# Moving the Newton steps of a row scale, the order of a weight's quantisation and a table load in an eight-core two-block transformer kernel

## The chip, the cores and the metric

One Trainium2 chip, 8 cores, one program on all of them. Each core works on one of the 8 sequences and on no data of another core. The metric is the device time of the slowest core in microseconds (us); lower is better.

## The reference, cut to what matters

Four stages with residual connections, on x of 8 x 128 x 256:

```
x = x + tanh(g) * attention0(layernorm(x), ctx, ctx)      # 32 query heads over 8 key heads of width 8
x = x + tanh(g) * ffn0(layernorm(x))                      # everything quantised, see below
x = x + tanh(g) * attention1(layernorm(x), ctx)           # 16 heads, latent keys, rope, 6 weight tensors
x = x + tanh(g) * ffn1(layernorm(x))                      # 4-bit weights plus low-rank parts

def ffn0(x):                                              # H, I = 256, 704
    xq, w1q, w2q = quant(x), quant(w_gate_up), quant(w_down)
    gate, up = split(xq @ w1q.T)
    return quant(silu(gate) * up) @ w2q.T
def quant(v): scale = max(max|v| over the row / 127, 1e-8); return clip(round(v / scale)) * scale
```

## The kernel before, in words

A core holds its 128 rows of x on the 128 partitions. The instruction streams of the engines are written out by hand, one list per engine in program order, tied by semaphores; the change touches the first 40 us, which are attention0 and ffn0. Loads are all issued by SyncE, in one fixed order.

attention0 (0 to 20 us): VectorE normalises x into `xh1` and splits it into bf16 parts in two halves (`sq_ready`), TensorE makes the scores of four key pairs (`scores0`), VectorE takes their maxima (`maximum0`), TensorE brings the negated maxima across (`shifts0`, copied out at L535 and L761), recomputes the scores in transposed form (`scores0T`), ScalarE takes exponentials, and TensorE forms the values and outputs. TensorE has matmuls on unused data between (`keep_warm`, 256 wide, and single ones 128 wide); five of them, on ones, open its list.

ffn0 needs: w1 (1408 rows of 256 in 11 tiles) with row scales; GpSimd multiplies tiles by the inverse scale and adds a large constant that rounds (L420), TensorE transposes them, ScalarE copies them to `W1T`. The row scales are brought to a `w1s_b` row in three parts (`w1s_ready` 1 to 3, ScalarE L557). x1, the input of ffn0, comes from VectorE; its normalisation needs an inverse root: GpSimd takes `pow` (L440) and one Newton step follows (L442 and L444, GpSimd), giving `y1`, and `y1_e`, `y1_q` (L446, L447), two multiples of it. VectorE waits for `y1_e` (L789), scales and rounds x1 (`xqm`, L790), TensorE transposes it (`xqT`) and makes gate and up. w2 (256 rows of 704, in two halves of 128) is quantised by GpSimd behind all this: L451 the inverse scale, L452 the scale, L454 the multiplication; between the halves it casts `lu_b` (126 x 1024) to bf16 (L457), which the low-rank part of ffn1 needs first at VectorE's L817. VectorE takes the maxima of w2's second half in two pieces (L791, L797), the last of them behind `xqT`.

Then VectorE multiplies gate and up by their scales (L803, L805), ScalarE takes Silu (L588; its function table is loaded by a one-element Silu at L570), VectorE forms the product `hm` (L808), its row maximum (L706) and the rounded `hqm` (L811, two pieces), TensorE transposes `hqm` and multiplies by w2. TensorE's own order here is: gate and up, `down_weights(0)` (transposes of w2, waits for `w2q_ready` 2), `keys1`, `down_scales0`, `down_weights(1)`, `(2)`, transposes of `hqm`, matmuls with w2.

Of the kernel before, what the change touches and what calls it, by code (L numbers as in the profile page):

```python
# [6 lines left out]
ALU = mybir.AluOpType  # L7
# [78 lines left out]
def stacked_ffn_attention_kernel(nc, x, ctx_kv, consts, shift_masks, expand, g_xattn, g_ffn, w1, w2, wkr, wqr, wqr_t, wo_t, kckv, wq_t, kcq, rope_q,  # L86
                                 up_a, up_b, dn_a, dn_b, b_up, b_dn, upq_t, dnq_t, scales, out):
    with ExitStack() as stack:
# [3 lines left out]
        def sem(name):  # L92
            return stack.enter_context(nc.semaphore(name))
# [127 lines left out]

        warm_set, newton = sem("warm_set"), sem("newton")
        w1_scaled, w1q_ready = sem("w1_scaled"), sem("w1q_ready")
# [139 lines left out]
        def _(pool):  # L363
# [73 lines left out]

            pool.wait_ge(ln_ve, 2)
            y0, half, a, y1, y1_e, y1_q = (rv[1][:, i:i + 1] for i in (1, 2, 3, 4, 5, 6))
            gp.tensor_tensor(y0, rv[1][:, 0:1], neghalf[:], ALU.pow).then_inc(newton, 1)  # L440
            pool.wait_ge(newton, 2)
            gp.tensor_scalar(a, y0, y0, half, ALU.mult, ALU.mult).then_inc(newton, 1)  # L442
            pool.wait_ge(newton, 3)
            gp.tensor_scalar(y1, a, 1.5, y0, ALU.add, ALU.mult).then_inc(newton, 1)  # L444
            pool.wait_ge(newton, 4)
            gp.tensor_scalar(y1_e, y1, 1.0 / QEPS, None, ALU.mult).then_inc(ln_pow, 1)  # L446
            gp.tensor_scalar(y1_q, y1, 1.0 / QMAX, None, ALU.mult).then_inc(newton, 1)  # L447

            for i in range(2):
                pool.wait_ge(w2_scaled, i + 1)  # L450
                gp.tensor_scalar(w2c[:, 2, i:i + 1], w2c[:, 2, i:i + 1], QMAX, 1.0 / QEPS, ALU.mult, ALU.min).then_inc(w2_inverse, 1)  # L451
                gp.tensor_scalar(w2c[:, 1, i:i + 1], w2c[:, 0, i:i + 1], 1.0 / QMAX, QEPS, ALU.mult, ALU.max)  # L452
                pool.wait_ge(w2_inverse, i + 1)
                gp.tensor_scalar(w2_in[:, i, :], w2_in[:, i, :], w2c[:, 2, i:i + 1], MAGIC, ALU.mult, ALU.add).then_inc(w2q_ready, 1)  # L454
                if i == 0:
                    pool.wait_ge(l_lu, 16 * NLU)
                    gp.tensor_copy(lu_part[:], lu_b[:]).then_inc(lu_part_ready, 1)  # L457
            power(2)
# [25 lines left out]
        def _(act):  # L484
# [69 lines left out]
            def gate_up_scales(g):  # L554
                a, b = g * 512, min(g * 512 + 512, FO)
                act.wait_ge(w1s_full, g + 1)
                sc.copy(w1s_b[:, a:b], scale_bank[g][:, 0:b - a]).then_inc(w1s_ready, 1)  # L557
# [9 lines left out]
            gate_up_scales(0)  # L567
            gate_up_scales(1)
            act.wait_ge(pool_setup, 7)
            sc.activation(junk[:, 0:1], junk[:, 1:2], ACT.Silu)  # L570
            gate_up_scales(2)

# [101 lines left out]
        def _(dve):  # L674
# [3 lines left out]
            def link(ins):  # L678

                linked[0] += 1  # L680
                ins.then_inc(dve_link, 1)
                dve.wait_ge(dve_link, linked[0])
# [5 lines left out]
            def variance_eps(n):  # L688
                v.tensor_scalar(rv[n][:, 0:1], mv[n][:, 1:2], LN_EPS, None, ALU.add).then_inc(ln_ve, 1)  # L689
                half = v.tensor_scalar(rv[n][:, 2:3], mv[n][:, 1:2], LN_EPS, -0.5, ALU.add, ALU.mult)  # L690
                if n == 1:
                    half.then_inc(newton, 1)
                else:
                    link(half)

# [26 lines left out]
            of = x0[:].rearrange("p (k e g d) -> p e k g d", k=KP, e=2, g=G)  # L722
            y1 = inverse_root(0)
            for r in range(SH):
                kr = slice(r * KP // SH, (r + 1) * KP // SH)
                v.tensor_scalar(to[:, 0, kr], of[:, 0, kr], mv[0][:, 0:1], y1, ALU.subtract, ALU.mult)
                link(v.tensor_scalar(to[:, 1, kr], of[:, 1, kr], mv[0][:, 0:1], y1, ALU.subtract, ALU.mult))
                h = slice(r * HQ // SH, (r + 1) * HQ // SH)
                qv = Sq[:, h, 0:KROWS].rearrange("p h (a d) -> p h a d", d=HD)
                n = HQ // SH  # L730
                link(v.tensor_copy(qv[:, :, 0:3, :], xh1[:, h].unsqueeze(2).broadcast_to([P, n, 3, HD])))
                link(v.tensor_tensor(rq1[:, h], xh1[:, h], qv[:, :, 0, :], ALU.subtract))
                link(v.tensor_copy(qv[:, :, 3:5, :], rq1[:, h].unsqueeze(2).broadcast_to([P, n, 2, HD])))
                link(v.tensor_tensor(rq2[:, h], rq1[:, h], qv[:, :, 3, :], ALU.subtract))
                v.tensor_copy(qv[:, :, 5, :], rq2[:, h]).then_inc(sq_ready, 1)
# [22 lines left out]
            v.tensor_reduce(w1c[:, 0, 0:1], w1_in[:, 0:1, :], X, ALU.max, apply_absolute_value=True)  # L758

            dve.wait_ge(shiftT_full, 2)  # L760
            v.tensor_copy(shifts[:, 1], shiftT[1]).then_inc(shifts_ready, 1)  # L761

            link(v.tensor_reduce(w1c[:, 0, 1:2], w1_in[:, 1:2, :], X, ALU.max, apply_absolute_value=True))
            inverse_maxima(w1c, *WPARTS[0], w1_scaled)
# [22 lines left out]
            link(v.reciprocal(qx[:, 2:3], qx[:, 0:1]))  # L787
            dve.wait_ge(ln_pow, 2)
            link(v.tensor_scalar(qx[:, 2:3], qx[:, 2:3], QMAX, rv[1][:, 5:6], ALU.mult, ALU.min))  # L789
            v.tensor_scalar(xqm[:], xh2[:], qx[:, 2:3], MAGIC, ALU.mult, ALU.add).then_inc(xq_ready, 1)  # L790
            link(v.tensor_reduce(w2_rows[:, 1, FI:FI + 1], w2_rows[:, 1, 0:FI // 2], X, ALU.max, apply_absolute_value=True))  # L791
            for c in range(DC):
                dve.wait_ge(xqT_full, c + 1)
                v.tensor_scalar(xqT[:, c, :], xqT_bank[c], MAGIC, None, ALU.subtract).then_inc(xqT_ready, 1)
            dve.wait_ge(newton, 5)
            v.tensor_scalar(qx[:, 1:2], qx[:, 0:1], rv[1][:, 6:7], QEPS, ALU.mult, ALU.max)
            link(v.tensor_reduce(w2c[:, 0, 1:2], w2_rows[:, 1, FI // 2:FI + 1], X, ALU.max, apply_absolute_value=True))  # L797
            v.reciprocal(w2c[:, 2, 1:2], w2c[:, 0, 1:2]).then_inc(w2_scaled, 1)

            dve.wait_ge(w1s_ready, 3)  # L800
            for i, (a, b) in enumerate(GPARTS):
                dve.wait_ge(gate_full, i + 1)
                v.scalar_tensor_tensor(gs[:, a:b], gate_at[i], qx[:, 1:2], w1s_b[:, a:b], ALU.mult, ALU.mult).then_inc(gs_ready, 1)  # L803
            dve.wait_ge(up_full, 2)
            v.scalar_tensor_tensor(us, PA[1][:, 0:FI], qx[:, 1:2], w1s_b[:, FI:FO], ALU.mult, ALU.mult).then_inc(us_ready, 1)  # L805
            dve.wait_ge(silu_ready, 2)
# [152 lines left out]
        def _(pe):  # L959
# [22 lines left out]
            pe.wait_ge(warm_set, 1)  # L982
            for _ in range(5):
                mm(bank[7][:, 0:D], at0[:, 0:P], at0[:])
# [16 lines left out]
            queries0(0)  # L1001
            mm(bank[7][:, 0:P], x0[:, 0:P], x0[:, 0:P])

# [63 lines left out]
            scores0(3)  # L1067
            keep_warm(1, bank[5])
            pe.wait_ge(sm_cast, 1)
# [64 lines left out]
            def down_scales0():  # L1134
                pe.wait_ge(w2q_ready, 2)
                pe.wait_ge(w1s_ready, 3)
                for oc in range(2):
                    ins = mm(w2s_bank[:, oc * P:(oc + 1) * P], w2c[:, 1, oc:oc + 1].broadcast_to([P, P]), ident)
                ins.then_inc(w2s_full, 1)
# [387 lines left out]
```

## Time and profile before

| | us |
|---|---|
| runs | 95.34, 98.87, 98.84 |
| median | 98.84 |
| the profiled execution, its own time | 94.91 |
| its span on the slowest core (core 4) | 93.1 |
| spans of the eight cores | 91.5 to 93.1 |
| TensorE, VectorE, ScalarE, GpSimd busy on core 4 | 82.6, 60.2, 46.9, 32.8 |

The own time is 1.8 us above the span: what lies around the first and the last instruction. Times in the rows are us from the span's start on the core named.

### The profile page before, as it was taken

How to read it: one execution, taken by the hardware profiler on the slowest of the kernel's cores; microseconds unless marked ns; L12 is line 12 of the kernel's file. 1: busy time of each engine (PE TensorE's matmuls, PEld its weight loads, DVE VectorE, ACT ScalarE, POOL GpSimd, SP SyncE). 2: the span in 40 equal slices, each digit the busy share in tenths (PEclk: the TensorE clock that was granted, in tenths of full speed). 3: DMA queues.
4: the chain of work that ended last, by engine and by line, in shares of the span. 5: the costliest groups of instructions: out<-in, count | busy, mean ns of one | idle time of the engine just before them, and what ended most of it. 6: DMA issues, size and time to landing. Idle time of an engine off the chain costs nothing.

```text
span 93.1 us, 1850 instructions; the slowest of 8 cores (91.5 to 93.1 us)
## 1 busy us (share of the span) xinstructions
PE 82.6 (89%) x670; PEld 61.1 (66%) x671; DVE 60.2 (65%) x158; ACT 46.9 (50%) x128; POOL 32.8 (35%) x73
## 2 busy tenths in 40 slices
PE   4966798989973999799999899999899999899990
PEld 4834454348831895388597688997786557778890
DVE  1389998999598937961266973986796961770011
ACT  5017417996895267888711136098469541206100
POOL 6294700788887000050005575527760000200000
PEclk9999999999999589999999999999999999999999
DMA  2698978999999999999963000000000000000001
GB/s 48 92 192 216 329 197 280 300 276 268 400 361 317 351 298 257 218 290 376 201 204 131 0 0 0 0 0 7 0 0 0 0 0 0 7 0 0 0 26 34
DMA packets 5397, 13.21 MB, mean 142 GB/s; under 512 B 1390, under 2 KB 2478, under 8 KB 5004
## 3 DMA queue, kind: packets, MB, share of 16 engines
q1 hardware_dynamic: 5388, 13.10, 48.5%
q8 instruction: 5, 0.08, 0.4%
q14 instruction: 4, 0.03, 0.1%
HBM read 12.97 MB, written 0.13 MB: 141 GB/s over the span
## 4 chain that ended last, share of the span: by engine, by line
PE 47%; POOL 17%; issue 16%; DVE 12%; ACT 3%; DMA 2%; POOLq 1%; DVEq 0%
PE PB L961 27%; PE PA L961 16%; POOL arena L420 5%; DMA x<-in_x 2%; POOL w_rows L454 2%; ACT N L507 2%; DVE arena L845 1%; DVE arena L847 1%; PE PB L964 1%; PE PA L964 1%; POOL arena L466 1%; DVE arena L886 1%; ACT arena L499 1%; POOL arena L478 1%; POOL lu_part L457 1%
## 5 line engine op out<-in xcount | busy, mean ns | idle before, releaser
L466 POOL TENSOR_TENSOR arena<-arena 96x512 f32<-96x512 f32 x7 | 8.9, 1265 | 9.9 <-DVE arena L847 9.8
L369 POOL TENSOR_TENSOR rv<-rv,neghalf 128x1 f32<-128x1 f32 x3 | 1.7, 565 | 23.5 <-DVE rv L689 23.5
L845 DVE TENSOR_TENSOR arena<-PB,rope_s 96x512 f32<-96x512 f32 x8 | 5.5, 686 | 5.8 <-PE PB L961 5.8
L961 PE MATMUL PA<-xT,wq_s 128*128 128x128 f32 x64 | 9.0, 283 | 0.0
L961 PE MATMUL PB<-arena,kcq_s 128*96 128x128 f32 x64 | 8.6, 277 | 0.0
L961 PEld LDWEIGHTS PA<-xT,wq_s 128*128 128x128 f32 x64 | 7.8, 191 | 1.1 <-issue 0.7
L961 PEld LDWEIGHTS PB<-arena,kcq_s 128*96 128x96 f32 x64 | 7.3, 163 | 0.7 <-issue 0.6
L619 ACT ACTIVATE arena<-PA,nm,rv 128x128 f32<-128x128 f32 x10 | 4.5, 459 | 3.4 <-DVE nm L866 3.3
L964 PE MATMUL PA<-cst,arena 128*128 128x128 f32 x42 | 6.1, 280 | 0.0
L847 DVE TENSOR_TENSOR arena<-PB,rope_s 96x256 f32<-96x256 f32 x16 | 5.9, 410 | 0.0
L961 PE MATMUL PB<-at 128*128 128x256 f32 x10 | 4.6, 650 | 1.2 <-DVE at L717 1.2
L964 PEld LDWEIGHTS PA<-cst,arena 128*128 128x128 f32 x42 | 4.6, 141 | 1.6 <-ACT arena L525 0.8
L961 PE MATMUL PA<-arena 48*128 48x128 bf16 (+2 forms) x72 | 4.4, 236 | 1.4 <-ACT arena L499 0.5
L609 ACT COPY arena<-PA 128x256 f32<-128x256 f32 x8 | 3.0, 371 | 4.8 <-PE PA L961 4.7
L886 DVE SCALAR_TENSOR_TENSOR arena<-arena,PB 128x512 f32<-128x512 int32 x4 | 2.6, 680 | 3.6 <-PE PB L961 3.6
L956 DVE SCALAR_TENSOR_TENSOR yo<-PB,rv,xb 128x128 f32<-128x128 f32 x2 | 0.7, 350 | 6.4 <-PE PB L961 6.4
L518 ACT ACTIVATE arena<-PA 128x1024 f32<-128x1024 f32 x4 | 4.0, 1023 | 1.7 <-PE PA L961 1.7
L961 PEld LDWEIGHTS PA<-arena 48*128 48x128 bf16 (+1 forms) x72 | 2.3, 93 | 3.7 <-issue 2.0
L741 DVE TENSOR_REDUCE mx<-PA 128x8 f32<-128x1024 f32 x4 | 4.7, 1216 | 0.0
L961 PE MATMUL PB<-x 128*128 128x256 f32 (+1 forms) x16 | 4.6, 370 | 0.0
L961 PEld LDWEIGHTS PB<-at 128*128 128x128 f32 x10 | 3.2, 332 | 1.9 <-DVE at L717 1.2
L420 POOL TENSOR_SCALAR arena<-arena,w1c 128x256 f32<-128x256 f32 x9 | 4.2, 486 | 0.3
(249 smaller groups left out, 203.6 us busy)
## 6 DMA issues: line engine op xcount, KB each, us to landing
wq_s<-in_wq_t SPq DMA_DIRECT2D x4, 512.0 KB, 16.7
kcq_s<-in_kcq SPq DMA_DIRECT2D x4, 384.0 KB, 19.6
wo_s<-in_wo_t SPq DMA_DIRECT2D x2, 512.0 KB, 11.7
wo_s<-in_wo_t SPq DMA_DIRECT2D x1, 1024.0 KB, 10.8
arena<-in_upq_t SPq DMA_DIRECT2D x1, 1024.0 KB, 16.4
arena<-in_dnq_t SPq DMA_DIRECT2D x1, 1024.0 KB, 16.9
arena<-in_w SPq DMA_DIRECT2D x1, 768.0 KB, 7.5
w_rows<-in_w SPq DMA_DIRECT2D x1, 704.0 KB, 10.8
```

The costliest lines, as they stand in the source:

```text
L420: gp.tensor_scalar(w1_in[:, k, :], w1_in[:, k, :], w1c[:, 2, k:k + 1], MAGIC, ALU.mult, ALU.add).then_inc(w1q_ready, 1)
L454: gp.tensor_scalar(w2_in[:, i, :], w2_in[:, i, :], w2c[:, 2, i:i + 1], MAGIC, ALU.mult, ALU.add).then_inc(w2q_ready, 1)
L466: gp.tensor_tensor(qr[n % QR_RING][0:HALF], qr[n % QR_RING][0:HALF], tt[n % TT_RING][0:HALF], ALU.add).then_inc(qr_ready[n], 1)
L518: sc.activation(PT[:, 2 * kp:2 * kp + 2, :].rearrange("p k c -> p (k c)"), PA[kp % 2][:], ACT.Exp, scale=SC0).then_inc(exp0_done, 1)
L609: sc.copy(qT[:, 2 * n:2 * n + 2, :], rope_stack(query_bank[n][:, 0:2 * P])).then_inc(ql_ready, 1)
L619: ins = sc.activation(P1[:, k, :], score_of(k), ACT.Exp, bias=nm1[:, k:k + 1], scale=rv[2][:, 4:5], accum_out=rs1[:, k:k + 1])
L741: v.tensor_reduce(mx0v[:, kp // PAIRS, :, kp % PAIRS, :], PA[kp % 2][:].rearrange("p (e g s) -> p e g s", e=2, s=P), X, ALU.max).then_inc( ...
L845: v.tensor_tensor(dst, q, cos.unsqueeze(1).broadcast_to([HALF, 2, 2 * P]), ALU.mult)
L847: ins = v.tensor_tensor(other[:, :, a * P:(a + 1) * P], q[:, :, (1 - a) * P:(2 - a) * P], rope_s[0:HALF, 1, a].unsqueeze(1).broadcast_to([ ...
L886: v.scalar_tensor_tensor(WU[:, at], upq[:, at], -7.5, ups_bank[b], ALU.add, ALU.mult).then_inc(up_dequant, 1)
L961: return nc.tensor.matmul(out_, lhsT, rhs, start=start, stop=stop, skip_group_check=True)
L964: return nc.tensor.transpose(out_, in_, ident)
```

## The change

The Newton step of ffn0's layernorm moves from GpSimd to VectorE: GpSimd keeps `pow` and makes one multiple of its result, VectorE does two small operations before L789 and a third before L796. GpSimd quantises both halves of w2 with nothing between; the scale of both halves in one instruction and the cast of `lu_b` come behind. ScalarE copies the third part of the scale row before it loads the Silu table, and VectorE waits for that part only ahead of the up product. VectorE normalises x in one piece per half head rather than in two, and takes the maximum of w1's second tile ahead of the copy of the second shift. Three matmuls on unused data change: one more at the start, one made wide, one made narrow. The first transposes of w1 stay behind the outputs of attention0.

```diff
-            pool.wait_ge(ln_ve, 2)
-            y0, half, a, y1, y1_e, y1_q = (rv[1][:, i:i + 1] for i in (1, 2, 3, 4, 5, 6))
-            gp.tensor_tensor(y0, rv[1][:, 0:1], neghalf[:], ALU.pow).then_inc(newton, 1)
-            pool.wait_ge(newton, 2)
-            gp.tensor_scalar(a, y0, y0, half, ALU.mult, ALU.mult).then_inc(newton, 1)
-            pool.wait_ge(newton, 3)
-            gp.tensor_scalar(y1, a, 1.5, y0, ALU.add, ALU.mult).then_inc(newton, 1)
-            pool.wait_ge(newton, 4)
-            gp.tensor_scalar(y1_e, y1, 1.0 / QEPS, None, ALU.mult).then_inc(ln_pow, 1)
-            gp.tensor_scalar(y1_q, y1, 1.0 / QMAX, None, ALU.mult).then_inc(newton, 1)
-
+            power(1)
+            pool.wait_ge(ln_pow, 2)
+            gp.tensor_scalar(rv[1][:, 5:6], rv[1][:, 1:2], 1.0 / QEPS, None, ALU.mult).then_inc(root_scaled, 1)
             for i in range(2):
                 pool.wait_ge(w2_scaled, i + 1)
                 gp.tensor_scalar(w2c[:, 2, i:i + 1], w2c[:, 2, i:i + 1], QMAX, 1.0 / QEPS, ALU.mult, ALU.min).then_inc(w2_inverse, 1)
-                gp.tensor_scalar(w2c[:, 1, i:i + 1], w2c[:, 0, i:i + 1], 1.0 / QMAX, QEPS, ALU.mult, ALU.max)
                 pool.wait_ge(w2_inverse, i + 1)
                 gp.tensor_scalar(w2_in[:, i, :], w2_in[:, i, :], w2c[:, 2, i:i + 1], MAGIC, ALU.mult, ALU.add).then_inc(w2q_ready, 1)
-                if i == 0:
-                    pool.wait_ge(l_lu, 16 * NLU)
-                    gp.tensor_copy(lu_part[:], lu_b[:]).then_inc(lu_part_ready, 1)
+            gp.tensor_scalar(w2c[:, 1], w2c[:, 0], 1.0 / QMAX, QEPS, ALU.mult, ALU.max).then_inc(w2_inverse, 1)
+            pool.wait_ge(l_lu, 16 * NLU)
+            gp.tensor_copy(lu_part[:], lu_b[:]).then_inc(lu_part_ready, 1)
             power(2)
@@ ScalarE
             gate_up_scales(0)
             gate_up_scales(1)
+            gate_up_scales(2)
             act.wait_ge(pool_setup, 7)
             sc.activation(junk[:, 0:1], junk[:, 1:2], ACT.Silu)
-            gate_up_scales(2)
@@ VectorE, variance_eps: n == 1 is linked like the others
-                if n == 1:
-                    half.then_inc(newton, 1)
-                else:
-                    link(half)
+                link(v.tensor_scalar(rv[n][:, 2:3], mv[n][:, 1:2], LN_EPS, -0.5, ALU.add, ALU.mult))
@@ VectorE
+            v.tensor_scalar(to[:, 0], of[:, 0], mv[0][:, 0:1], y1, ALU.subtract, ALU.mult)
+            link(v.tensor_scalar(to[:, 1], of[:, 1], mv[0][:, 0:1], y1, ALU.subtract, ALU.mult))
             for r in range(SH):
-                kr = slice(r * KP // SH, (r + 1) * KP // SH)
-                v.tensor_scalar(to[:, 0, kr], of[:, 0, kr], mv[0][:, 0:1], y1, ALU.subtract, ALU.mult)
-                link(v.tensor_scalar(to[:, 1, kr], of[:, 1, kr], mv[0][:, 0:1], y1, ALU.subtract, ALU.mult))
@@
+            link(v.tensor_reduce(w1c[:, 0, 1:2], w1_in[:, 1:2, :], X, ALU.max, apply_absolute_value=True))
             dve.wait_ge(shiftT_full, 2)
             v.tensor_copy(shifts[:, 1], shiftT[1]).then_inc(shifts_ready, 1)
-
-            link(v.tensor_reduce(w1c[:, 0, 1:2], w1_in[:, 1:2, :], X, ALU.max, apply_absolute_value=True))
@@
-            dve.wait_ge(ln_pow, 2)
-            link(v.tensor_scalar(qx[:, 2:3], qx[:, 2:3], QMAX, rv[1][:, 5:6], ALU.mult, ALU.min))
+            dve.wait_ge(root_scaled, 1)
+            link(v.scalar_tensor_tensor(rv[1][:, 3:4], rv[1][:, 1:2], rv[1][:, 2:3], rv[1][:, 1:2], ALU.mult, ALU.mult))
+            link(v.scalar_tensor_tensor(rv[1][:, 4:5], rv[1][:, 3:4], 1.5, rv[1][:, 5:6], ALU.add, ALU.mult))
+            link(v.tensor_scalar(qx[:, 2:3], qx[:, 2:3], QMAX, rv[1][:, 4:5], ALU.mult, ALU.min))
@@
-            dve.wait_ge(newton, 5)
+            link(v.tensor_scalar(rv[1][:, 6:7], rv[1][:, 4:5], QEPS / QMAX, None, ALU.mult))
@@
-            dve.wait_ge(w1s_ready, 3)
+            dve.wait_ge(w1s_ready, 2)
             for i, (a, b) in enumerate(GPARTS):
...
             dve.wait_ge(up_full, 2)
+            dve.wait_ge(w1s_ready, 3)
@@ TensorE
-            for _ in range(5):
+            for _ in range(6):
                 mm(bank[7][:, 0:D], at0[:, 0:P], at0[:])
@@ behind queries0(0)
-            mm(bank[7][:, 0:P], x0[:, 0:P], x0[:, 0:P])
+            keep_warm(1, bank[7])
@@ behind scores0(3)
-            keep_warm(1, bank[5])
+            mm(bank[5][:, 0:P], x0[:, 0:P], x0[:, 0:P])
@@ down_scales0
-                pe.wait_ge(w2q_ready, 2)
+                pe.wait_ge(w2_inverse, 3)
```

## Rows read from the trace of the kernel before

**Rows 1.** Span and mean granted TensorE clock of each core

```profile
core 4: 93.1 us, clock 0.982
core 5: 92.5 us, clock 0.982
core 6: 93.0 us, clock 0.998
core 7: 91.5 us, clock 1.000
```

**Rows 2.** Chain in order of time, core 4: start, us, what

```profile
23.64 0.68 POOL rv L440
27.44 0.98 POOL lu_part L457
30.02 1.11 PE PB L964 x4
```

**Rows 3.** Busy time in a stretch, core 4; granted clock is the third last

```profile
30.00:33.50 3.50, 3.48 (x22) 2.93 (x23) 3.09 (x7) 0.93 (x2) 0.00 (x0) 0.51 1.00 336
```

**Rows 4.** Timeline of VectorE and TensorE, core 4, 5 to 16 us

```profile
7.64 0.55 DVE L727 TENSOR_SCALAR xh<-x,mv,rv 128x64 f32<-128x64 f32 x1
8.95 0.80 PE L961 MATMUL PA<-arena 48*128 48x128 bf16 x16 [0.49 <-ACT arena L497]
9.75 2.35 DVE L741 TENSOR_REDUCE mx<-PA 128x8 f32<-128x1024 f32 x2
15.81 0.23 DVE L761 COPY arena<-PB 128x128 bf16<-128x128 bf16 x1 [0.28 <-PE PB L1016]
```

**Rows 5.** Timelines, two-input VectorE operations with and without GpSimd beside them, core 4

```profile
4.93 0.31 POOL L387 TENSOR_TENSOR rk<-ctx,arena 128x64 f32<-128x64 f32 x1
4.97 0.28 DVE L701 SCALAR_TENSOR_TENSOR rv<-rv 128x1 f32<-128x1 f32 x1
40.84 0.16 DVE L701 SCALAR_TENSOR_TENSOR rv<-rv 128x1 f32<-128x1 f32 x1
21.18 0.35 DVE L779 SCALAR_TENSOR_TENSOR x<-at,tx,x 128x128 f32<-128x128 f32 x1
```

**Rows 6.** The same on core 5, GpSimd and VectorE

```profile
21.41 1.88 POOL L420 TENSOR_SCALAR arena<-arena,w1c 128x256 f32<-128x256 f32 x4
21.94 0.55 DVE L779 SCALAR_TENSOR_TENSOR x<-at,tx,x 128x128 f32<-128x128 f32 x1
```

**Rows 7.** Timeline of GpSimd, core 4

```profile
25.22 0.23 POOL L446 TENSOR_SCALAR rv<-rv 128x1 f32<-128x1 f32 x1
26.59 0.85 POOL L454 TENSOR_SCALAR w_rows<-w_rows,w2c 128x704 f32<-128x704 f32 x1
```

**Rows 8.** Timeline of VectorE, core 4, 25 to 31 us

```profile
25.57 0.21 DVE L789 TENSOR_SCALAR qx<-qx,rv 128x1 f32<-128x1 f32 x1 [1.04 <-POOL rv L446]
27.75 0.16 DVE L798 RECIPROCAL w2c<-w2c 128x1 f32<-128x1 f32 x1
28.35 1.07 DVE L803 SCALAR_TENSOR_TENSOR arena<-PA,qx,arena 128x320 f32<-128x320 f32 x2 [0.43 <-ACT arena L557]
30.39 0.89 DVE L808 TENSOR_TENSOR arena<-arena 128x704 f32<-128x704 f32 x1
```

**Rows 9.** Timeline of TensorE, core 4, 25 to 31 us

```profile
25.37 0.70 PE L961 MATMUL PA<-x 128*128 128x256 f32 x2
26.27 0.30 PE L964 MATMUL PA<-cst,xqm 128*128 128x128 f32 x1 [0.20 <-DVE xqm L790]
```

**Rows 10.** Timelines of VectorE and TensorE, core 7: `hqm` and its transposes

```profile
32.48 0.72 DVE L811 TENSOR_SCALAR arena<-arena,qh 128x384 f32<-128x384 f32 x2
32.95 0.66 PE L964 MATMUL PA<-cst,arena 128*128 128x128 f32 x4
```

**Rows 11.** Timeline of ScalarE, core 4

```profile
26.45 1.28 ACT L570 ACT_TABLE_LOAD   x1
27.75 0.20 ACT L570 ACTIVATE junk<-junk 128x1 f32<-128x1 f32 x1
```

More of the change, by code:

```diff
@@ L220, in stacked_ffn_attention_kernel @@
         at0_taken = sem("at0_taken")
-        warm_set, newton = sem("warm_set"), sem("newton")
+        warm_set, root_scaled = sem("warm_set"), sem("root_scaled")
         w1_scaled, w1q_ready = sem("w1_scaled"), sem("w1q_ready")
@@ L689, in variance_eps @@
                 v.tensor_scalar(rv[n][:, 0:1], mv[n][:, 1:2], LN_EPS, None, ALU.add).then_inc(ln_ve, 1)
-                half = v.tensor_scalar(rv[n][:, 2:3], mv[n][:, 1:2], LN_EPS, -0.5, ALU.add, ALU.mult)
-                if n == 1:
-                    half.then_inc(newton, 1)
-                else:
-                    link(half)
+                link(v.tensor_scalar(rv[n][:, 2:3], mv[n][:, 1:2], LN_EPS, -0.5, ALU.add, ALU.mult))
             def inverse_root(n):
```

## The prediction

> **What bounds the kernel now.** I read the spans of the cores first. They differ by 1.6 us for the same program: core 7, 91.5 us, never shows a lowered granted clock, core 4, 93.1 us, does, and core 6 is at 93.0 [rows 1]. Then the chain of work that ended last, in order of time: from 16.6 to 30.0 us it runs through GpSimd almost without a break, w1's tiles, `pow` and the Newton step, w2's first half, the cast of `lu_b`, w2's second half, and only then TensorE's transposes of w2 at 30.02 [rows 2]. Third, busy time by stretches: between 30.0 and 33.5 us core 4's TensorE is busy all the time at a granted clock of 0.51, the level of 1.2 GHz, behind a stretch in which it waited [rows 3]. So core 4 pays twice for GpSimd's list: about 1.5 us of waiting, then the lower clock. Last, the timelines of VectorE and TensorE between 25 and 31 us [rows 8, 9], for what comes second.
>
> **Part by part; all times are core 4's.** *Up to 16 us.* Four normalising operations become two of twice the width. The first pair gets some 0.1 us longer, the second, of which one operation alone takes 0.55 us, disappears; VectorE is some 0.65 us ahead at its first maximum. But that waits for scores: TensorE began the first two groups at 8.95, the first group, half of them, is out at 9.35, and comes 0.1 later now, at 9.5 with the signal. VectorE started at 9.75 [rows 4]: 0.25 us gained, the rest is hidden. The maximum moved ahead of the copy at 15.81 fills the 0.28 us for which VectorE waited there; the copy, and with it the exponentials and attention's output, come 0.2 us earlier, the w1 maxima 0.6. I take 0.23 us for `pow`, as GpSimd is early enough. The sixth opening matmul and the widened filler fall into gaps of TensorE ahead of 8.95, the narrowed one takes 0.25 us out of its list; without these gaps each costs at most some 0.45 or 0.25 us.
>
> *Newton.* `pow` starts 23.64 and takes 0.68 [rows 2]. Before, VectorE got its factor at 25.57 [rows 8]. Now GpSimd makes one multiple: from 24.42, 0.1 behind `pow`. The same kind of operation started 25.22 and let VectorE go at 25.57, 0.35 later [rows 7, 8]: VectorE's first step starts at 24.77, the second 0.27 later at 25.04 and takes 0.16 if nothing disturbs it [rows 5], L789 at 25.24, `xqm` at 25.48. That would be 0.33 us earlier than before. The extra link and the third step cost 0.1 ahead (VectorE waits there anyway) and 0.2 behind `xqT`.
>
> *What GpSimd does meanwhile.* It goes straight into w2: L451 at 24.72, the first half at about 25.05, busy for 0.85 [rows 7]. That meets Newton's second step at 25.04, which has two inputs in SBUF. Rows of before show what such a meeting does. L701 takes 0.16 us alone and 0.28 where L387 started 0.04 before it, ending with it; L779 takes 0.35 alone and 0.55 on core 5, where it began inside a run of w1's tiles of 0.47 us each [rows 5, 6]. The operation that finds GpSimd inside one of these waits for its end. Whichever of the two starts first is a toss, by my numbers 0.01 us apart. I take VectorE first; then `xqm` itself, on the same terms, finds GpSimd busy until 25.90 and ends at about 26.03 instead of 26.16. With the 0.23 from above this is 0.36 us earlier for `xqT`; TensorE's filler, ending at 26.07 before [rows 9] and 0.23 earlier now, allows no more.
>
> The Trainium skill, page "SBUF — State Buffer", section "SBUF: two separate sides", says that VectorE and GpSimd share a port pair under an exclusive lock, held for a whole instruction by the one that starts first, and that a VectorE operation with two SBUF inputs, or in a two-port mode, needs it. By that rule the waits above are certain, without it `xqT` would be 0.4 us earlier and the product below 0.45. L701 and L779 agree with it.
>
> *w2.* The first half is no limit. The second waits for VectorE's L798, which ended at 27.91 [rows 8]: 0.36 earlier, 0.2 later for the third step, so 27.75. GpSimd starts L451 0.1 later, L454 0.34 after that at 28.19 and ends at 29.04, so that TensorE has w2 at 29.09 instead of 30.02 [rows 2]: 0.93 us gained. The cast of 0.98 to 1.04 us leaves this path and runs 29.3 to 30.33. GpSimd's queue idles some 2 us ahead of L798; what it had there was in the way, not in need.
>
> *Scale rows and Silu.* VectorE waited 0.43 us ahead of L803 for the third part [rows 8]. Without it the gate products follow L798 at 27.7, 0.65 earlier. The table load of 1.28 us [rows 11] moves behind a copy of 0.4: it starts at 26.6 and Silu can run from 28.1, when the first gate product is ready, 28.2. `hm` could start at 29.72 instead of 30.39, 0.67 earlier. It has two SBUF inputs and meets the cast: it would wait until 30.33 and need 704 elements at 0.96 a ns, 0.73: end 31.06 instead of 31.28. Bounds: 0.67 gained if they don't disturb each other, 0.22 if they do; I take 0.22, as L779 is the nearest row, a two-input operation against a GpSimd one.
>
> The Trainium skill, page "ScalarE: Activation LUTs", section "What ACT_TABLE_LOAD costs", adds a drain of some 1.38 us to each load. By it Silu would be ready at 29.3 and the product start at 30.4, a gain of nothing. The rows say otherwise: the load of 1.28 us started 26.45 and the operation behind it 27.75, 0.02 after its end [rows 11].
>
> *Who is last.* TensorE is 0.93 early at w2 and its four groups behind it are its own; it then needs `hqm`. On core 7, at full clock, the first piece of `hqm` (32.48 plus 0.42) and TensorE's arrival (32.95) met within 0.1 us [rows 10]. So there only the smaller gain counts, 0.22, and TensorE waits 0.7 us ahead of the transposes of `hqm`: the wait for w2 turns in part into one for VectorE. From there on TensorE's list is dense and no chain row shows a transfer behind the first load, so the gain reaches the end.
>
> **The sum.** A core without a lowered clock: 91.5 to 91.3. A core like 5: 92.5 to 92.3. A core like 4 is bound by TensorE there, gains 0.93: 93.1 to 92.2, or less still if its clock isn't lowered. Core 6's early loss I expect the two longer fillers to reduce. Slowest 92.3, 0.8 under 93.1; own time 94.91 - 0.8 = 94.1. The median of the runs shown, 98.84, is 3.93 above the profiled execution, as two of the three runs are while one, 95.34, is near it. On that median's scale: 98.0.
>
> **Rivals.** (1) *The shared access doesn't bind*: for it, the 0.16 us of L701 at 40.84. Gain 0.65 at full clock, the slowest 91.8 to 91.9: own time 93.6, 97.6 on the median's scale. (2) *GpSimd wins the toss*: Newton's second step waits until 25.9, `xqm` ends at 26.57 less 0.23, 0.18 later than before, w2 0.39 earlier, `hm` ends 31.60, 0.3 later than before. A full-clock core 91.8, the slowest 92.8: 94.65, or 98.6. (3) *The clock is kept*: the wait ahead of w2 falls from 1.5 to 1 us and the fillers close the early gaps, so the slowest core is one at full clock, 91.3: 93.1, or 97.0. Against it: only one core in eight had the late loss, five others show one elsewhere. (4) *Slower, by the clock*: TensorE gets a second wait, ahead of `hqm`, and a narrower filler at 13 us. If one core has core 6's early loss (93.0 - 91.5 = 1.5) and core 4's (1.6) on top of rival 2, it is 91.5 + 0.3 + 3.1 = 94.9: 96.7, or 100.6. It decides from 1.3 us lost on a core of rival 2. That the change doesn't do what it says is partly so in the forecast: w2's halves do not run together, the second waits for VectorE.
>
> **How the numbers follow.** Forecast 0.33, rival (1) 0.20, (2) 0.28, (3) 0.11, (4) 0.08. The likeliest gives 98.0. The range leaves out (4): its lower end is the own time of rival (1) less 0.2, 93.4, since the median of a few runs may fall either way (95.34 or 98.87 before), its upper end 99.1, rival (2) with 0.5 for an unlucky clock. Two per cent is 1.9 us and about what a measurement of this kernel can tell from no change. Faster by more: rival (3) and a part of (1), 0.14. Slower by more: (4), 0.07. Within: 0.79.
>
> **What the profile after would show.** Newton's second step at 0.16 us or some 1 us; `xqm`'s duration; w2's second half from 28.2; `hm` at 0.89 us or 1.3; TensorE waiting ahead of the transposes of `hqm` on full-clock cores; scores' maximum from 9.5; the granted clock of the slowest core behind w2. I am wrong if the cores' spans differ by more than the 1.6 us of before, if the copy at 15.8 is not earlier, or if TensorE's wait stays at w2.

## Result: the change makes the kernel slower by 1.3 per cent

| | before | after |
|---|---|---|
| median, us | 97.09 (94.74 to 98.87, 4 runs) | 96.35 (96.24 to 96.58, 4 runs) |
| the profiled execution, own time | 94.91 | 96.43 |
| span of its slowest core | 93.1 | 94.6 |
| span of a core whose clock was never lowered | 91.5 | 92.2 |
| ratio, after to before | | 1.0133, 95% interval 1.0075 to 1.019 |

The ratio, which is what counts here, takes on both sides only executions that lie within 1.5 per cent of their kernel's fastest and in which neither half of the chip is behind at a lower clock: four of the five on record of the changed kernel, but only 32 of the 76 of before that ran beside the experiments, whose median over all is 96.0. By the ratio the change is a small loss; it is no gain by either count, as no execution of the changed kernel took less than 96.2. I had forecast a gain of 0.8 us on the slowest core.

First the spans of the cores of the changed kernel, with the mean granted clock.

```profile
core 0: 92.7 us, clock 0.982
core 1: 93.1 us, clock 0.982
core 2: 94.4 us, clock 0.963
core 3: 92.2 us, clock 1.000
core 4: 94.6 us, clock 0.946
...
core 6: 92.2 us, clock 1.000
core 7: 94.1 us, clock 0.964
```

Beside [rows 1] they show two losses at once. A core at full clock went from 91.5 to 92.2 (cores 3 and 6): 0.7 us that have nothing to do with the clock. And three cores stand at a mean clock of 0.946 to 0.964, where in the profiled execution of before none was below 0.981: cores 2, 4 and 7, 1.9 to 2.4 us behind cores 3 and 6. Before, the slowest core was 1.6 behind the fastest.

**The loss at full clock.** Core 3, timeline of VectorE: start, us, line, operation, output and inputs, and in brackets the idle time ahead with what ended it.

```profile
15.68 0.23 DVE L749 COPY arena<-PB 128x128 bf16<-128x128 bf16 x1
...
22.25 0.55 DVE L765 SCALAR_TENSOR_TENSOR x<-at,tx,x 128x128 f32<-128x128 f32 x1
...
23.16 0.21 DVE L768 BATCH_NORM_AGGREGATE mv<-st_x 128x2 f32<-128x12 f32 x1
...
24.50 0.17 DVE L773 RECIPROCAL qx<-qx 128x1 f32<-128x1 f32 x1
25.08 0.74 DVE L775 SCALAR_TENSOR_TENSOR rv<-rv 128x1 f32<-128x1 f32 x1 [0.41 <-DVE qx L773]
25.85 0.16 DVE L776 SCALAR_TENSOR_TENSOR rv<-rv 128x1 f32<-128x1 f32 x1
...
26.30 0.35 DVE L778 TENSOR_SCALAR xqm<-xh,qx 128x256 f32<-128x256 f32 x1
...
30.55 1.33 DVE L797 TENSOR_TENSOR arena<-arena 128x704 f32<-128x704 f32 x1
...
33.23 0.71 DVE L800 TENSOR_SCALAR arena<-arena,qh 128x384 f32<-128x384 f32 x2
```

The same core, timeline of GpSimd.

```profile
21.12 2.02 POOL L420 TENSOR_SCALAR arena<-arena,w1c 128x256 f32<-128x256 f32 x4
23.65 0.57 POOL L369 TENSOR_TENSOR rv<-rv,neghalf 128x1 f32<-128x1 f32 x1 [0.50 <-DVE rv L680]
24.31 0.24 POOL L440 TENSOR_SCALAR rv<-rv 128x1 f32<-128x1 f32 x1
...
24.96 0.85 POOL L445 TENSOR_SCALAR w_rows<-w_rows,w2c 128x704 f32<-128x704 f32 x1
...
28.98 0.85 POOL L445 TENSOR_SCALAR w_rows<-w_rows,w2c 128x704 f32<-128x704 f32 x1
...
30.11 1.04 POOL L448 CAST lu_part<-lu_b 126x1024 bf16<-126x1024 f32 x1
```

And TensorE, core 3.

```profile
29.89 0.66 PE L953 MATMUL PB<-cst,w_rows 128*128 128x128 f32 x4 [0.93 <-POOL w_rows L445]
...
33.71 0.66 PE L953 MATMUL PA<-cst,arena 128*128 128x128 f32 x4 [0.55 <-DVE arena L800]
```

And for comparison core 7 of before, VectorE's copy and GpSimd's `pow`.

```profile
15.66 0.23 DVE L761 COPY arena<-PB 128x128 bf16<-128x128 bf16 x1 [0.28 <-PE PB L1016]
23.47 0.67 POOL L440 TENSOR_TENSOR rv<-rv,neghalf 128x1 f32<-128x1 f32 x1
```

Read the timelines of VectorE and GpSimd together. `pow` (L369) waits 0.50 us for VectorE: GpSimd is early, as I had it. The first Newton step (L775) takes 0.74 us and ends at 25.82; GpSimd's w2 operation beside it runs 24.96 to 25.81. The step of one number per row has waited for the end of the other. `hm` (L797) likewise: 1.33 instead of 0.89 [rows 8], ending at 31.88, 0.73 behind the cast's end at 31.15. The Trainium skill, page "SBUF — State Buffer", section "SBUF: two separate sides", has an exclusive lock here, for which the loser waits to the end of the other's whole instruction; both of these agree. TensorE waits 0.93 for w2 instead of some 1.5, and then 0.55 for `hqm`, a wait that is new: its transposes start 33.71, where [rows 10] have 32.95. These 0.76 us account for the 0.7 of the full-clock cores.

**The loss by the clock.** Core 4 of the changed kernel by stretches: TensorE, its weight loads, VectorE, ScalarE, GpSimd busy, then the granted clock, the share of the DMA engines and GB/s.

```profile
14.00:16.00 2.00, 1.62 (x23) 0.93 (x21) 1.90 (x8) 1.51 (x2) 0.00 (x0) 1.00 1.03 364
16.00:18.00 2.00, 1.97 (x20) 0.91 (x20) 1.97 (x4) 1.42 (x2) 1.59 (x5) 0.55 1.06 205
18.00:20.00 2.00, 2.00 (x16) 0.55 (x16) 1.86 (x4) 1.17 (x2) 1.82 (x5) 0.50 0.85 235
20.00:22.00 2.00, 2.00 (x14) 0.34 (x3) 0.00 (x0) 1.38 (x5) 1.61 (x6) 0.50 1.02 300
22.00:24.00 2.00, 2.00 (x16) 2.00 (x15) 1.08 (x4) 0.98 (x4) 1.06 (x3) 0.74 1.01 336
```

From 16 to 23 us TensorE is busy nearly all the time at 0.50 to 0.55, the level of 1.2 GHz, behind a stretch in which it was busy for 1.62 of 2 us. This core is low once more from 30 us, as before:

```profile
30.00:32.00 2.00, 2.00 (x8) 0.92 (x7) 1.75 (x5) 1.23 (x4) 1.03 (x2) 0.50 1.02 324
```

In the profiled execution of before, no core was low for more than some 3.5 us in all (0.98 mean clock), and the low stretch that I argued from lay at 30 us [rows 3]. What stands ahead of the place where it falls, on core 3, whose clock did not fall:

```profile
12.85 0.49 PE L950 MATMUL PB<-x 128*128 128x128 f32 x2
13.59 0.73 PE L950 MATMUL PA<-arena 48*128 48x512 bf16 x10 [0.25 <-DVE mx L728]
...
15.96 1.39 PE L950 MATMUL PA<-arena 48*128 48x512 bf16 x20 [0.41 <-DVE arena L749]
```

The first is the narrowed matmul on unused data, and behind it a gap of 0.25 us that the wide one filled. The second gap was 0.32 us on core 7 of before.

### The profile page after: what moved, and what is told of

Same layout as the page of the kernel before. It is cut to its first block, busy times and chain, and to the rows that moved or that the text cites. A ratio compares the mean times of both kernels' runs of the same rounds, so it can differ in the third digit from the quotient of the medians.

```text
span 94.6 us, 1854 instructions; the slowest of 8 cores (92.2 to 94.6 us)
## 1 busy us (share of the span) xinstructions
PE 85.9 (91%) x673; PEld 62.3 (66%) x673; DVE 60.8 (64%) x159; ACT 47.2 (50%) x128; POOL 31.6 (33%) x69
## 4 chain that ended last, share of the span: by engine, by line
PE 48%; DVE 25%; issue 15%; POOL 4%; DMA 3%; ACT 2%; POOLq 1%; DVEq 0%
PE PB L950 26%; PE PA L950 19%; DVE mx L728 5%; DMA x<-in_x 3%; PE PA L953 2%; DVE arena L834 1%; DVE arena L836 1%; POOL arena L457 1%; DVE arena L875 1%; POOL arena L469 1%; DVE arena L794 1%; POOL tb L471 1%; DVE arena L797 1%; DVE qh L693 1%; ACT N L498 1%
## 5 line engine op out<-in xcount | busy, mean ns | idle before, releaser
L369 POOL TENSOR_TENSOR rv<-rv,neghalf 128x1 f32<-128x1 f32 x4 | 2.3, 568 | 24.5 <-DVE rv L680 24.5
L953 PEld LDWEIGHTS PA<-cst,arena 128*128 128x128 f32 x42 | 5.2, 155 | 2.7 <-ACT arena L516 1.7
L953 PE MATMUL PA<-cst,arena 128*128 128x128 f32 x42 | 6.7, 300 | 0.2 <-DVE arena L800 0.2
L950 PE MATMUL PA<-arena 48*128 48x128 bf16 (+2 forms) x72 | 5.2, 264 | 1.4 <-ACT arena L490 0.5
L950 PE MATMUL PB<-at 128*128 128x256 f32 x12 | 5.2, 620 | 1.2 <-DVE at L704 1.2
L950 PEld LDWEIGHTS PB<-at 128*128 128x128 f32 x12 | 3.9, 333 | 2.1 <-DVE at L704 1.2
```

Of the source, the lines that this page charges most:

```text
L369: gp.tensor_tensor(rv[n][:, 1:2], rv[n][:, 0:1], neghalf[:], ALU.pow).then_inc(ln_pow, 1)
L950: return nc.tensor.matmul(out_, lhsT, rhs, start=start, stop=stop, skip_group_check=True)
L953: return nc.tensor.transpose(out_, in_, ident)
```

## The experiments

Eleven kernels ran. A filler is a matmul on unused data. "Full clock" below is the median span of cores with a mean clock above 0.99, over all executions of a kernel that the ratio uses; the "slowest" is the median, over executions, of the slowest core; "two lows" is the share of cores at a mean clock of 0.955 to 0.972, which is what some 7 us at the low level leave (3.5 us leave 0.98). Before, in its executions beside these runs: full clock 91.6, slowest 93.0 to 93.2, two lows 0 to 0.05. After: 92.2, 94.5, 0.28 (four executions).

**1. The wide matmul back.** In the changed kernel:

```diff
             scores0(3)
-            mm(bank[5][:, 0:P], x0[:, 0:P], x0[:, 0:P])
+            keep_warm(1, bank[5])
```

> The changed kernel with the one filler behind the scores' last group wide again. Theory A (the loss is mostly lowered clock, brought by the narrow filler and the gap behind it): no core shows the granted clock lowered for two stretches in a row between 16 and 23 us, the slowest core falls from 94.6 to about 93.1, full-clock cores stay at 92.2; ratio to before 1.00. Theory B (the loss is the waits of VectorE for GpSimd): the clock pattern stays and the ratio too, 1.013.

Measured: ratio to before 1.0078 (1.0012 to 1.0144), full clock 92.1, slowest 94.1, two lows 0.05 instead of 0.28 (0.06 of the cores were lower still). At full clock nothing moved; the second low stretch became rare. Ratio and slowest core improved by half a per cent, within the intervals. The expectation of theory A, 93.1 and a ratio of 1.00, missed: only cores with a single low stretch stand there, and half of the eight executions have a core at 0.946.

**2. GpSimd held back.** In the changed kernel, one wait ahead of w2's first half:

```diff
             gp.tensor_scalar(rv[1][:, 5:6], rv[1][:, 1:2], 1.0 / QEPS, ...).then_inc(root_scaled, 1)
+            pool.wait_ge(xq_ready, 1)
             for i in range(2):
```

> The changed kernel, but GpSimd waits for xqm before it touches w2, for which it has some 2.8 us to spare. Theory B (Newton's first step on VectorE stands behind w2's first half): the step falls from 0.74 to about 0.25 us, xqm comes 0.8 us earlier, limited to 0.4 for its transposes by the filler ahead of them, w2 is ready about 28.5 to 29.2 instead of 29.84; the product hm still meets the cast, so a full-clock core gains 0.2 to 0.5 of its 92.2. Rival (the step is slow for a reason of its own, or the signal from GpSimd is late): it stays at 0.74 and nothing moves. The clock losses stay: ratio 1.005 to 1.01.

Measured: ratio 1.0073 (1.0026 to 1.012), full clock 91.6 instead of 92.2, slowest 93.8, two lows 0.34. Core 7, VectorE and then GpSimd:

```profile
24.83 0.22 DVE L776 SCALAR_TENSOR_TENSOR rv<-rv 128x1 f32<-128x1 f32 x1 [0.40 <-DVE qx L774]
...
29.78 1.33 DVE L798 TENSOR_TENSOR arena<-arena 128x704 f32<-128x704 f32 x1
```

```profile
25.97 0.23 POOL L444 TENSOR_SCALAR w2c<-w2c 128x1 f32<-128x1 f32 x1 [1.65 <-DVE xqm L779]
26.30 0.85 POOL L446 TENSOR_SCALAR w_rows<-w_rows,w2c 128x704 f32<-128x704 f32 x1
```

The step takes 0.22 us as soon as the w2 operation does not run beside it: 0.52 us were this meeting, and a full-clock core gained 0.6 (I had 0.2 to 0.5). The product is still 1.33. The gap of 0.40 ahead of the step stays, which I come to in 6.

**3. The cast back between the halves as well.** Experiment 2 with

```diff
+                if i == 0:
+                    pool.wait_ge(l_lu, 16 * NLU)
+                    gp.tensor_copy(lu_part[:], lu_b[:]).then_inc(lu_part_ready, 1)
```

behind the first half's multiplication, and not behind both.

> As e2_hold, and the cast of lu_b back between w2's halves. Theory B: hm falls from 1.33 to 0.89 us as nothing of GpSimd runs beside it; a full-clock core ends at 91.2 to 91.4 against 92.2. Rival (hm is slow because of its own operands): 1.33 stays. w2's second half starts at most 0.3 later than with the hold alone, as the cast now ends near its scale. Ratio 1.00 to 1.005 while the clock losses stay.

Measured: ratio 0.9999 (0.9921 to 1.0077), full clock 91.1, slowest 93.3, two lows 0.23. The product takes 0.89 again; TensorE waits longer for w2 but no longer for `hqm`, core 7:

```profile
29.38 0.66 PE L955 MATMUL PB<-cst,w_rows 128*128 128x128 f32 x4 [1.26 <-POOL w_rows L446]
...
32.48 0.61 PE L955 MATMUL PA<-cst,arena 128*128 128x128 f32 x4
```

Moving the cast behind both halves gained 0.3 us at w2 and cost 0.44 at `hm`, and `hm` is the later of the two.

**4. The narrow matmul alone, in the kernel before.**

```diff
             scores0(3)
-            keep_warm(1, bank[5])
+            mm(bank[5][:, 0:P], x0[:, 0:P], x0[:, 0:P])
```

> The kernel before with only the one filler narrowed. Theory A: cores with the clock lowered between 16 and 23 us appear as in the changed kernel, the slowest core 94 us or more, ratio 1.01. Theory B: as before, 1.00; 0.1 us of TensorE's list is gained where it was in the way.

Measured: ratio 1.0129 (1.0008 to 1.0249), full clock 91.4, slowest 94.45, two lows 0.19, over four executions. Narrowing one matmul gains a core at full clock 0.1 to 0.2 us and makes the slowest core, which is the metric, 1.4 us later by these medians: as large as the whole result. On its slowest core, 3 (95.0 us), the clock falls at the same place:

```profile
16.00:18.00 2.00, 1.68 (x23) 0.82 (x21) 1.62 (x6) 1.64 (x2) 0.25 (x2) 0.85 1.05 266
18.00:20.00 2.00, 2.00 (x20) 0.62 (x18) 1.97 (x3) 1.85 (x2) 1.82 (x5) 0.50 0.90 194
20.00:22.00 2.00, 2.00 (x16) 0.34 (x8) 1.37 (x4) 1.15 (x5) 1.68 (x6) 0.50 0.97 302
22.00:24.00 2.00, 2.00 (x11) 1.38 (x8) 0.22 (x1) 1.29 (x4) 1.76 (x6) 0.50 0.99 289
```

This core also has the slow start that is described under "The early loss" below and that the changed kernel doesn't have, and cores 4, 6 and 7 (93.8 to 94.1) have their low stretches mostly elsewhere, at 7 to 15 and 30 to 35 us. So the 1.4 us aren't the price of the stretch at 16 to 23 us alone. A count of cores is the firmer evidence. Over all executions on record, whether the ratio uses them or not, cores below a mean clock of 0.975 are 27 to 40 per cent in the four kernels with the narrow filler (after and experiments 2, 3 and 4), 12 per cent before, and 0 to 19 per cent in the others.

**5. Both mended.** Experiment 3 with the wide matmul of experiment 1.

> The changed kernel with three things added: GpSimd holds w2's first half back until xqm is out, the cast of lu_b goes back between w2's halves, and the narrowed matmul on unused data behind the fourth group of scores is wide again. Theory (two independent causes): the hold and the cast give back the 0.7 us at full clock, as in the run that had both, so a full-clock core stands at 91.0; the wide filler removes the second low stretch at 16 to 23 us, so the slowest core is one with a single low stretch, 92.2 to 92.5. Ratio to the kernel before 0.99. Rival (the wide filler costs TensorE what it takes, now that nothing else waits): full-clock cores 91.2 to 91.3 and the slowest 92.5 and over, ratio 1.00. Rival (the second low stretch comes from something else in the change): some core at 93.2 again.

Measured: ratio 0.9915 (0.9855 to 0.9975), full clock 91.1, slowest 92.3, two lows 0.06. The forecasts of the theory came out within 0.1 us, though 5 of the 88 cores still stand at 93.0 to 93.3. To the kernel of experiment 3 the wide filler gives nothing at full clock and 1.0 us on the slowest core. The two causes add, within the intervals: 0.85 per cent faster than before, 2.2 per cent better than the changed kernel.

**6. Where are the 0.4 us ahead of the first Newton step?** In experiment 5's kernel the first step waits for `pow` alone, the second for the multiple:

```diff
-            dve.wait_ge(root_scaled, 1)
+            dve.wait_ge(ln_pow, 2)
             link(v.scalar_tensor_tensor(rv[1][:, 3:4], ...))
+            dve.wait_ge(root_scaled, 1)
             link(v.scalar_tensor_tensor(rv[1][:, 4:5], ...))
```

> The former kernel, with VectorE's first Newton step waiting for pow alone and only the second step for the multiple. It asks where the 0.4 us go between the end of the reciprocal and the first step, in which nothing that the step waits for is still running in the profile. Theory (the signal of the root's multiple comes about 0.35 after that multiple has started, and the step follows it by the same delay every engine shows): the first step starts right behind the reciprocal, about 24.5 instead of 24.8, the second then waits for the multiple and starts at 24.8, xqm 0.2 earlier, 25.3; full-clock cores 0.1 to 0.2 us faster, 90.8 to 90.9. Rival (VectorE waits for its own reciprocal, not for GpSimd): the first step still starts 0.4 behind the reciprocal and nothing moves, 91.0.

Measured: ratio 0.9928 (0.9867 to 0.9989), full clock 91.0. The gap is 0.32 on all eight cores, against 0.39 to 0.40 on all eight in experiment 5: GpSimd's late signal is refuted as the main cause, and so is the rival in its form, as the step starts 0.07 us earlier than it did.

**7. The early part undone.** Experiment 5's kernel with x normalised in halves, and w1's second maximum behind the copy of the second shift:

```diff
+                kr = slice(r * KP // SH, (r + 1) * KP // SH)
+                v.tensor_scalar(to[:, 0, kr], of[:, 0, kr], ...)
+                link(v.tensor_scalar(to[:, 1, kr], of[:, 1, kr], ...))
...
-            link(v.tensor_reduce(w1c[:, 0, 1:2], w1_in[:, 1:2, :], ...))
             dve.wait_ge(shiftT_full, 2)
             v.tensor_copy(shifts[:, 1], shiftT[1]).then_inc(shifts_ready, 1)
+            link(v.tensor_reduce(w1c[:, 0, 1:2], w1_in[:, 1:2, :], ...))
```

> The mended kernel with the early part of the change undone: VectorE normalises x in halves again, and takes w1's second maximum behind the copy of the second shift. Theory (the early part gains 0.2 us up to the copy of the second shift, and a later meeting of x1 with GpSimd's w1 tiles takes it back): the copy 0.2 later, bn_aggr and all behind it where they were, full-clock cores 91.0, within 0.1. Rival (the early gain is real and reaches the end): full-clock cores 91.2 to 91.3, the ratio 0.2 to 0.3 per cent worse than the mended kernel's.

Measured: ratio 0.988 (0.9811 to 0.9949), full clock 90.9: no worse without the early edits, if anything better. The copy is 0.2 us later in the mean of the eight cores, as expected. And the gap ahead of the Newton step is gone, core 3:

```profile
24.28 0.17 DVE L775 RECIPROCAL qx<-qx 128x1 f32<-128x1 f32 x1
24.48 0.22 DVE L777 SCALAR_TENSOR_TENSOR rv<-rv 128x1 f32<-128x1 f32 x1
```

In experiment 5, core 4, it is there, though GpSimd's multiple started 0.19 us ahead of VectorE's reciprocal in both kernels:

```profile
24.10 0.16 DVE L775 RECIPROCAL qx<-qx 128x1 f32<-128x1 f32 x1
24.66 0.22 DVE L777 SCALAR_TENSOR_TENSOR rv<-rv 128x1 f32<-128x1 f32 x1 [0.39 <-DVE qx L775]
```

**8. w2's order alone, in the kernel before.** Both halves together, the scales in one instruction and the cast behind, TensorE waiting for the scales; nothing else.

> The kernel before with only w2's order changed: both halves together, the scales of both in one instruction and the cast of lu_b behind, TensorE waiting for these scales. Theory (on a full-clock core VectorE's hqm, not w2, decides, and the product finds GpSimd in the cast): w2 is ready about 0.9 us earlier, TensorE's wait moves from there to the transposes of hqm, hm takes 1.0 to 1.3 us instead of 0.89, and a full-clock core is 0 to 0.4 us slower than before, 91.5 to 91.9. Rival (w2's order is the bound, as I put it for a core with a low stretch there): a full-clock core 91.0 or less, ratio 0.995.

Measured: ratio 0.9959 (0.9922 to 0.9997), full clock 91.5, slowest 93.0. Core 1, TensorE:

```profile
29.07 0.66 PE L963 MATMUL PB<-cst,w_rows 128*128 128x128 f32 x4 [0.75 <-POOL w_rows L453]
...
32.99 0.66 PE L963 MATMUL PA<-cst,arena 128*128 128x128 f32 x4 [0.65 <-DVE arena L810]
```

w2 comes 0.76 us earlier than the 29.83 us of core 7 before, and the transposes of `hqm` start at 32.99 against 32.95 [rows 10]: the wait has moved, whole, to VectorE. The product took 0.89 here, as it began at 30.28, 0.05 us before the cast ended; my expectation of 1.0 to 1.3 missed. The full-clock core stands where the theory had it, though the ratio is near the 0.995 that I had given to the rival. Over all executions cores below a mean clock of 0.975 are 3 per cent here and 11 per cent in before beside it, which I did not follow up.

**9 to 11. What the gap hangs on.** Experiment 5's kernel with two more small operations on unused columns ahead of VectorE's first maximum, where it waits anyway; with the halves alone; with the order of w1's maximum alone.

```diff
+            v.tensor_scalar(rv[0][:, 5:6], rv[0][:, 0:1], 1.0, None, ALU.mult)
+            link(v.tensor_scalar(rv[0][:, 6:7], rv[0][:, 0:1], 1.0, None, ALU.mult))
             dve.wait_ge(pool_setup, 7)
             maximum0(0)
```

> The mended kernel with two more small VectorE operations on unused columns, in the place ahead of the first maximum where VectorE waits for scores. In all kernels so far in which x is normalised in one piece, the first Newton step starts 0.39 to 0.42 us behind the end of the reciprocal on every core though nothing it waits for is running; where it is normalised in halves, it starts at once. Theory (the gap hangs on the place of the step in VectorE's list of instructions, as the halves put more instructions ahead of it): the two operations make the gap go, the step starts at once, xqm is 0.27 to 0.4 us earlier, 25.0 to 25.1 on a core as core 4 of the mended kernel, TensorE allows 0.27 of it, full-clock cores 90.7 to 90.8. Rival (it hangs on what the halves do, not on their number): the gap stays at 0.39, 91.0.

> The mended kernel with x normalised in halves again, the order of w1's second maximum as in the changed kernel. If the gap ahead of the first Newton step hangs on the number of VectorE's instructions ahead of it, or on the halves themselves, it is gone here, as with both early edits undone; copy of the second shift 0 to 0.2 us later than in the mended kernel, full-clock cores 90.8 to 91.0. If it hangs on the order of w1's maximum, it stays and a full-clock core stands at 91.1 to 91.2.

> The mended kernel with w1's second maximum behind the copy of the second shift again, x normalised in one piece. The number of VectorE's instructions ahead of the Newton step is that of the mended kernel. If the gap hangs on this number it stays at 0.39 and full-clock cores are at 91.0 to 91.1; if it hangs on the order of the maximum, it goes, and they are at 90.7 to 90.8.

Measured, in this order: ratio 0.9868 (0.9788 to 0.9947), 0.9967 (0.99 to 1.0033), 0.9792 (0.9709 to 0.9875); full clock 90.9, 91.0, 90.8; slowest 92.1, 92.3, 91.65. The gap is gone with two instructions that compute nothing of use, on every core. First 9, core 2:

```profile
24.18 0.16 DVE L777 RECIPROCAL qx<-qx 128x1 f32<-128x1 f32 x1
24.38 0.22 DVE L779 SCALAR_TENSOR_TENSOR rv<-rv 128x1 f32<-128x1 f32 x1
```

It is gone with the halves alone too. With the maximum's order alone, core 1, it is smaller and stands one instruction later:

```profile
24.30 0.22 DVE L777 SCALAR_TENSOR_TENSOR rv<-rv 128x1 f32<-128x1 f32 x1
24.69 0.16 DVE L778 SCALAR_TENSOR_TENSOR rv<-rv 128x1 f32<-128x1 f32 x1 [0.17 <-DVE rv L777]
```

So the gap hangs mainly on what stands far ahead of it in VectorE's list of instructions, and not on what the step computes. The number of instructions ahead doesn't settle it alone: 11 has as many as 5; there I had the gap unchanged at 0.39 or gone, and missed both. At full clock 9 was expected at 90.7 to 90.8 and stands at 90.9. Why the place costs 0.4 us isn't shown: the trace of experiment 5, core 4, has no instruction transfer between 22 and 26 us. The last kernel is the best, 2.1 per cent faster than before, over four executions:

```profile
core 0: 91.6 us, clock 0.980
core 1: 90.7 us, clock 1.000
...
core 4: 91.9 us, clock 0.981
```

Only a fifth of its cores had a low stretch, as in experiment 7 (0.81 and 0.80 without one, over 4 and 5 executions); with the maximum ahead of the copy it is about half (0.48 to 0.54 without one, experiments 5, 9 and 10). The long low stretch from 16 to 23 us is not gone with the wide filler either: in the profiled executions three cores of experiment 10 and one of 9 have it. TensorE's wait for the copy is 0.32 us with the copy first and 0.40 with the maximum first, which fits; but a kernel that changed only this on before wasn't run, and the executions are few.

**The early loss, and the two longer fillers.** In before, some cores at full clock are 1.5 us late, as core 6 in [rows 1]. The traces show where. The same eight matmuls on cores 6 and 7 of before, whose granted clock reads 1.00 on both:

```profile
7.52 1.03 PE L998 MATMUL PB<-ident_b,arena 128*128 128x128 bf16 x8
7.45 0.62 PE L998 MATMUL PB<-ident_b,arena 128*128 128x128 bf16 x8 [0.37 <-DVE arena L735]
```

TensorE on core 6 runs like this from 6.5 to 14 us. In before and experiments 4 and 8, which lack the sixth opening matmul and the widened filler, 69 of 752 cores read full clock and are late by over 0.7 us; in all kernels that have both it is 2 of 736. Up to its first maximum the kernel of experiment 7 differs from before in these two matmuls alone, and there it is 1 of 48. A single low stretch between 8 and 14 us, on three cores in the profile of before, is on none of the 80 cores in the profiles with the longer fillers. So what I expected of the two longer fillers on cores like 6 came out, and the result hides it. No kernel with these two alone was run, so their worth in us isn't measured.

## Why the prediction was wrong

On the slowest core I had 92.3 us, and the median measured is 94.5. Of these 2.2 us, 0.9 were lost at full clock (91.3 forecast, 92.2 measured), by two terms: the 0.23 us for `pow` and the toss. The other 1.3 lie in the distance from a full-clock core to the slowest (1.0 forecast, 2.3 measured), by the clock.

**The bound: half right.** TensorE's wait for w2 was real, and its end did come earlier. But I priced the slowest core by its own gain at w2 ("gains 0.93") where the same text showed that on a full-clock core `hqm` and w2 met within 0.1 us. Experiment 8 shows that w2's order alone is worth nothing at full clock.

**Up to 16 us: the first failed term.** The first maximum starts 9.54 on core 3 (I said 9.5), but core 7 of before had it at 9.61, not at core 4's 9.75. The copy stands at 15.68, on core 7 of before at 15.66: on full-clock cores nothing was gained, and in the mean of the cores that lost nothing before it 0.1 us, where I had 0.2. Then VectorE's second half of x1 meets GpSimd's w1 tiles: 0.55 us at L765 (0.40 at L779 on core 7 before), the price that I had from [rows 6] and had not applied here. So `pow` starts at 23.65 against 23.47, 0.18 later where "I take 0.23 us for `pow`" had it earlier. That w1's maximum "fills" the wait of 0.28 was also wrong in its detail: it takes 0.41, so the copy is held, and TensorE waits 0.40 instead of 0.32.

**Newton: the failed step at full clock.** "Whichever of the two starts first is a toss, by my numbers 0.01 us apart. I take VectorE first." VectorE was not first. It started 0.40 to 0.42 late behind its reciprocal, on every core, so that the first step, not only the second, came behind GpSimd's start at 24.96, and waited to 25.82. Rival 2 had this mechanism with its price, for the second step: `xqm` "0.18 later than before", a full-clock core at 91.8. Measured were `xqm` 0.66 later (26.30 against 25.64 on core 7 before) and 92.2, as the first step was held and `pow` came 0.41 later than I had it. The 0.35 from the multiple's start to VectorE's is not contradicted (0.39 in experiment 7, where the step starts right behind the reciprocal). What no row of before could show is the gap of 0.4: VectorE waited 1.04 us at that place [rows 8], and whether the gap was there, hidden in the wait, isn't shown.

**`hm` and the cast: the mechanism right.** 1.33 us, ending 0.73 behind the cast, as worked out; TensorE waiting 0.55 ahead of `hqm` (I said 0.7). The gain of 0.22 there needed an early `xqm`. The cast costs 0.4 to 0.5 us at full clock (experiment 2 to 3), so it stood better where it was: without it GpSimd waits 0.74 us there for VectorE's maximum (experiment 2), a gap that took most of the cast.

**The table and the scale rows: right.** On core 3 the table load took 1.28 us and the next operation on ScalarE followed at once; Silu then waited 0.90 for the gate product. VectorE's wait of 0.43 [rows 8] is gone.

**The clock: the larger failed step.** I counted the narrowed matmul only as 0.25 us "out of its list" of TensorE, and the low clock that it can bring not at all, save in rival 4 with a chance of 0.08. There I asked that one core have "core 6's early loss" and core 4's late one. The first of these is gone in the changed kernel, and no such coincidence was needed: 0.28 of the cores had two low stretches' worth, and in each execution the slowest core is one with two or more. What share of the result this one edit has isn't settled: 1.0133 falls to 1.0078 with it mended, 1.0129 comes with it alone, and the intervals overlap. My sum let the slowest core gain more than a full-clock core, 0.8 against 0.2; it lost more. Core 4's low stretch at 30 us stayed, though TensorE no longer waited for w2 there.

**The sum, as measured, at full clock.** With the held step and the cast mended a core stands at 91.1, against 91.5 to 91.6 before: that is what the rest of the change gives. The held step costs 0.6 (experiment 2), the cast 0.5 (experiments 2 to 3): 92.2. The sum closes because each price is a difference of the same runs. The slowest core stood 1.5 above a full-clock core before and stands 2.3 above it now: 94.5. I had 94.1 - 1.8 = 92.3 there. My range, 93.4 to 99.1, held the median of 96.35 by luck: its scale was the median of three runs, 3.9 above the profiled execution, and beside the profiled execution's 94.91 I had put 94.1, where 96.43 was measured.

## What to carry to other kernels

Where two engines share an access, the order in which two operations start decides, and it may hang on 0.1 us: do not leave it to chance, but put a wait ahead of the long operation that is not urgent (here one wait on GpSimd was worth 0.6 us). Price a shortened filler by how often it lets the clock fall on the slowest of eight cores, not by its duration. Before an operation is moved into an engine's long wait, remember that the wait can hide costs that no row shows. And compare a core with its like: rows of one core, set against another's, hold differences of 0.1 to 0.2 us that are not the change's.

## What was not expected of the hardware

- A gap of 0.38 to 0.42 us ahead of one small VectorE instruction, the same on all eight cores of five kernels, with nothing that it waits for still running in the profile; 0.32 with the waits split in another way, 0.17 and one instruction later with another order of two early operations, and none with two instructions more ahead of it.
- An operation on one number per row was held for 0.5 us (0.74 to 0.76 against 0.22) by a GpSimd operation that started 0.1 us ahead of it; where the GpSimd operation was held back it took 0.22 on every core.
- A matmul narrowed by 128 columns at 13 us, behind which TensorE was still busy for 1.6 to 2.0 of every 2 us, goes with a granted clock of 0.50 from 16 to 23 us on three of eight profiled cores of the changed kernel, and with two lows on 0.28 of its cores (0.19 with that edit alone, 0 to 0.05 before).
- On some cores of before TensorE's matmuls take 1.03 instead of 0.62 us from 6.5 to 14 us while the granted clock reads 1.00; with one more opening matmul and one filler made wide this was all but gone.
